# Turning the key rows' exponentials by DMA transposes instead of TensorE transposes

**Profile.** One profiled execution on the slowest core, in us unless ns is written; L12 is line 12 of the kernel. 1 busy time (PEld: TensorE's weight loads), 2 busy tenths in 40 slices (PEclk: granted clock), 3 DMA queues, 4 the chain that ended last, 5 costly groups with the idle time before them and its releaser, 6 DMA issues. The chain is left out here.

```text
span 3064.8 us, 45759 instructions
## 1 busy us (share of the span) xinstructions
PE 2877.8 (94%) x17600; PEld 1676.2 (55%) x17600; DVE 1586.2 (52%) x3444; ACT 972.4 (32%) x1541; POOL 159.2 (5%) x619
## 2 busy tenths in 40 slices
PE   3889899998989999899869999999999999999999
PEld 2666566566666566566434544545445445445444
DVE  5787878788787878878563222222222222222221
ACT  4554536365464545534351001011011010110110
POOL 0000000000000000000000000000000000000000
PEclk7999999999999999999979999999999999999999
DMA  7224234152422425124161111011011011011010
GB/s 277 75 97 173 83 112 171 70 206 76 164 112 87 170 96 206 49 97 165 55 213 56 42 42 55 28 56 56 28 56 56 28 56 56 28 56 49 35 42 28
DMA packets 58782, 276.35 MB, mean 90 GB/s; under 512 B 4611, under 2 KB 4611, under 8 KB 33539
## 3 DMA queue, kind: packets, MB, share of 16 engines
q1 hardware_dynamic: 58566, 273.33, 24.0%
HBM read 206.20 MB, written 67.11 MB: 89 GB/s over the span
## 5 line engine op out<-in xcount | busy, mean ns | idle before, releaser
L185 PE MATMUL bw_bank<-wt,lnT 128*128 128x512 f16 x4608 | 1013.1, 380 | 1.7 <-DVE wt L172 1.6
L185 PEld LDWEIGHTS bw_bank<-wt,lnT 128*128 128x128 f16 x4608 | 451.2, 98 | 536.7 <-DVE wt L172 3.7
L1246 DVE SCALAR_TENSOR_TENSOR xt<-bw_bank,unscale,xt 128x512 f32<-128x512 f32 x128 | 93.2, 749 | 895.1 <-PE bw_bank L1359 895.1
L185 PE MATMUL w_bank<-ctxN,probT 128*128 128x512 f16 x1536 | 339.0, 381 | 3.3 <-DVE xt L652 1.9
L185 PE MATMUL bw_bank<-w,lnT 128*128 128x512 f16 x1536 | 337.3, 379 | 0.0
L1229 ACT ACTIVATE lnT<-bt_bank 128x512 f16<-128x512 f32 x128 | 66.5, 603 | 662.5 <-PE bt_bank L1388 662.5
L185 PEld LDWEIGHTS w_bank<-ctxN,probT 128*128 128x128 f16 x1536 | 149.5, 98 | 200.0 <-DVE xt L652 15.6
L185 PEld LDWEIGHTS bw_bank<-w,lnT 128*128 128x128 f16 x1536 | 148.3, 98 | 174.1 <-issue 0.8
L185 PE MATMUL t_bank<-ctxT,ln3T 128*128 128x512 f16 x768 | 170.7, 379 | 4.7 <-DVE expT L642 2.8
L185 PE MATMUL t_bank<-w,ln3T 128*128 128x512 f16 x768 | 171.0, 379 | 4.0 <-DVE expT L642 4.0
L652 DVE TENSOR_TENSOR xt<-w_bank,xt 128x512 f32<-128x512 f32 x256 | 158.9, 682 | 2.7 <-PE w_bank L912 2.4
(11 more groups left out here) (160 smaller groups left out, 3373.4 us busy)
## 6 DMA issues: line engine op xcount, KB each, us to landing
xt<-x SPq DMA_DIRECT2D x64, 1024.0 KB, 7.0
crow<-c_rows SPq DMA_DIRECT2D x32, 1024.0 KB, 5.0
ctxN<-c_rows SPq DMA_DIRECT2D x32, 1024.0 KB, 5.3
x<-xt SPq DMA_DIRECT2D x32, 1024.0 KB, 4.6
out<-xt SPq DMA_DIRECT2D x32, 1024.0 KB, 5.5
w<-c_cols SPq DMA_DIRECT2D x16, 1024.0 KB, 9.0
ctxT<-c_cols SPq DMA_DIRECT2D x16, 1024.0 KB, 8.7
ln2T<-w SPq DMA_DIRECT2D x32, 512.0 KB, 6.0
```

The costliest lines, as they stand in the source:

```text
L185: last = nc.tensor.matmul(dst, left(hl, c), right(hr, c), start=(c == 0 and n == 0), stop=(stop and c == blocks - 1 and n == 2))
L1246: nc.vector.scalar_tensor_tensor(part, wbank.bank("main", slot, k)[:], unscale[:, 0:1], part, ALU.mult, ALU.add).then_inc(wbank.sem("main" ...
```

**Starting point.**

| | before |
|---|---|
| time, median of 3 runs | 3066.12 us |
| span of the profiled execution | 3064.8 us |
| TensorE busy | 2877.8 us (94%) |
| VectorE busy | 1586.2 us (52%) |
| ScalarE busy | 972.4 us (32%) |
| mean granted TensorE clock | 0.974 |
| DMA moved | 276.35 MB |

**Task.**

```python
x = x + _L0_xattn_ref(_layernorm(x), ctx, ctx)     # the change acts here
x = x + _L0_ffn_ref(_layernorm(x), route_w, A, Bw)
x = x + _L1_xattn_ref(_layernorm(x), ctx)
x = x + _L1_ffn_ref(_layernorm(x), W, b, A, B, gate_w, gate_b)

def _L0_xattn_ref(q, k, v):            # 8 heads, channels = 512 context rows of a batch
    ...
    qh = softmax(qh, axis=3)
    kh = softmax(kh, axis=1)           # along the 2048 positions
    kvs = einsum('bnhd,bnhe->bhde', kh, vh)
    out = einsum('bnhd,bhde->bnhe', qh, kvs)
    ...
```

**Change tried.** The exponentials are split into float16 halves from SBUF, in one instruction per half, into two new buffers. SyncE then issues one transposing transfer per half, from these buffers into expT, each with 16 as its semaphore count. The next load of crow waits for the two splits. The kvs product waits for both transfers; a transfer waits for the previous tile's kvs product. The stage "expT" leaves the ring of PSUM banks. SyncE's program is unrolled instead of looped, and the program is built with a smaller DMA scratch area.

```diff
+    exp_half = [sb("exp_high", [P, D], F16), sb("exp_low", [P, D], F16)]
...
-    T_STAGES = [("expT", 4, 1), ("scores", 1, -2), ...
+    T_STAGES = [("scores", 1, -2), ...
...
+    half_ready = [counted("exp_high_ready", [("exp", 1, 1)]), counted("exp_low_ready", [("exp", 1, 1)])]
+    turned = [counted("exp_high_turned", [("exp", 16, 1)]), counted("exp_low_turned", [("exp", 16, 1)])]
...  SyncE
                     if here(slot, 1):
-                        tbank.wait_read(sp, "expT", slot, 3)
+                        for h in range(2):
+                            sp.wait_ge(half_ready[h].sem, half_ready[h].after("exp", slot))
                     sp.dma_start(crow[:], c_rows[bass.ds(b * ROWS + j * P, P), :]).then_inc(c_loaded.sem, 16)
+                if here(slot, 1):
+                    if here(slot, 0):
+                        wbank.wait_filled(sp, "kvs", slot.back(1))
+                    for h in range(2):
+                        sp.wait_ge(half_ready[h].sem, half_ready[h].after("exp", slot))
+                        sp.dma_start_transpose(expT[:, h, :, :], exp_half[h][:]).then_inc(turned[h].sem, 16)
...
-            for s in range(first, TPB):
-                stages(Slot(s))
-            with sp.Fori(0, (batches - 2) // 2) as r:
-                for s in range(TPB, 3 * TPB):
-                    stages(Slot(s, r))
-            for s in range(tiles - TPB, tiles + 2):
+            for s in range(first, tiles + 2):
                 stages(Slot(s))
...  ScalarE
                 if here(slot, 1):
-                    high("expT", slot, expT, 4, scale=PS)
+                    act.wait_ge(cexp_ready.sem, cexp_ready.after("cexp", slot.back(1)))
+                    if here(slot, 0):
+                        act.wait_ge(turned[0].sem, turned[0].after("exp", slot.back(1)))
+                    nc.scalar.activation(exp_half[0][:], crow[:], ACT.Copy, scale=PS).then_inc(half_ready[0].sem, 1)
...  VectorE
                 if here(slot, 1):
-                    low("expT", slot, expT, 4, scale=PS)
+                    dve.wait_ge(half_ready[0].sem, half_ready[0].after("exp", slot))
+                    if here(slot, 0):
+                        dve.wait_ge(turned[1].sem, turned[1].after("exp", slot.back(1)))
+                    nc.vector.scalar_tensor_tensor(exp_half[1][:], crow[:], PS, exp_half[0][:], ALU.mult, ALU.subtract
+                                                   ).then_inc(half_ready[1].sem, 1)
...  TensorE
-                if here(slot, 1):
-                    pe.wait_ge(cexp_ready.sem, cexp_ready.after("cexp", slot.back(1)))
-                    transposed(tbank, "expT", slot, lambda c: crow[:, c * P:(c + 1) * P])
...
-                    tbank.wait_read(pe, "expT", slot, 3)
+                    for h in range(2):
+                        pe.wait_ge(turned[h].sem, turned[h].after("exp", slot))
...
-    nc = bacc.Bacc("TRN2", target_bir_lowering=False, num_devices=1)
+    nc = bacc.Bacc("TRN2", target_bir_lowering=False, num_devices=1, dynamic_dma_scratch_size=1024)
```

More of the change, by code:

```diff
@@ L294, in counted @@
         return Counted(sem(name), stages, tiles, per_round, first)
-    T_STAGES = [("expT", 4, 1), ("scores", 1, -2), ("whT", 1, -1), ("probT", 1, -2), ("ln2T", 4, 0), ("ln3T", 4, -1)]
+    T_STAGES = [("scores", 1, -2), ("whT", 1, -1), ("probT", 1, -2), ("ln2T", 4, 0), ("ln3T", 4, -1)]
     W_STAGES = [("down", 1, -1), ("num", 6, 0), ("attn1", 4, 0), ("kvs", 1, 1), ("up", 4, -1), ("pv", 4, -2)]
@@ L304, in pass_a @@
     pool_steps = counted("pool_steps", [("attn1", 2, 0), ("up", 3, -1), ("ln1", 2, 1)])
-    high_ready = counted("t_high", [("expT", 4, 1), ("probT", 1, -2), ("ln3T", 4, -1)])
+    half_ready = [counted("exp_high_ready", [("exp", 1, 1)]), counted("exp_low_ready", [("exp", 1, 1)])]
+    turned = [counted("exp_high_turned", [("exp", 16, 1)]), counted("exp_low_turned", [("exp", 16, 1)])]
+    high_ready = counted("t_high", [("probT", 1, -2), ("ln3T", 4, -1)])
     scan_loaded = counted("scan_loaded", [("scan", 16, 0)])
```

**Outcome.** Change in run time: +0.24%.

The changed kernel takes 3073.53 us (median of 15 runs, 3070.66 to 3080.39) against 3066.12 us before in the same comparison: ratio 1.0024, 95% interval 1.0017 to 1.0031. It is slower by 0.24%, where 1.0% faster was forecast; the time lies inside the range. The span of the profiled execution grew from 3064.8 to 3072.0 us, although TensorE's busy time fell by 45.3 us, from 2877.8 to 2832.5. In what follows, a turn is the transposing transfer of one half, a keys product is the product over the keys of one tile (the kvs product), and the third slot is the third of the four slots of a batch.

A forecast was written before the change was run, and what follows sets the result against it. TensorE was taken to bound the first half; 24 tiles at 1.75 us give 42 us, less about 10 us for waits, 32 us, so 3034 us, 8 times in 10 between 3012 and 3170 us.

The forecast's parts named there:

- the sum of the gain: First half, TensorE: 24 tiles save 1.75 us each by dropping 16 transposes, 42 us, less about 10 for waits: 32 us.
- about 10 us for waits that appear: First half: deduction from the 42 us saved on TensorE for new waits, leaving 32 us.
- the load of the next key rows: DMA queue: 1 MB issued ahead of both transposing transfers at about 807.6 us, landing in 5.0 us, by about 812.7.
- 1.5 were forecast: Steady state: both transposing transfers land at about 817.7 us, some 1.5 us before the product over the keys needs them.
- The strongest way to a slower kernel: Transposing transfers at half rate: pair ends 3.5 us late, some 66 us lost, about 3132 us; slower by over 0.2%: 0.40.
- the sum for the load and the pair: DMA queue: 5.0 us for the 1 MB load plus 5 us for two transposing transfers of 0.5 MB each.
- The steady gain: First half, TensorE: 1.75 us saved per tile in 24 of 32 tiles.
- almost nothing is won there: Third tile of each batch: TensorE already waits 0.62 us for VectorE, whose start hangs on the same routing product.
- the turn's lateness does not matter: Third tile of each batch: the load goes out later, at 851.17 us, but VectorE delays the product anyway.

**Why the prediction was wrong.**

The forecast was 3034 us, faster by 1.0%; the kernel measured 3073.5 us, slower by 0.24%.

**The main cause.** The change replaces 1.75 us of TensorE's work per tile by a way round through SyncE's queue that takes some 10 us from the low half's end to the landed turn, the transposing transfer (40.6 to 51.0 us in the first tile). In the first four tiles TensorE has no other work to fill this, and the way round stands on the chain of dependent steps: the fourth tile's product over the keys started at 163.4 us instead of 140.8, 22.6 us late. With only these four tiles transposed on TensorE again it started at 139.6 us. That kernel took 3066.5 us, because of stops in the second half that the kernel before and the changed one do not have; with 48 transposes that nobody reads at the start of TensorE's program the stops were gone and it took 3055.5 us, ratio 0.9968 to the kernel before, where the change as made has 1.0024.

**The step that failed.** The step was the sum of the gain: the prediction added up 24 tiles at 1.75 us, 42 us, less about 10 us for waits that appear. It treated the first tiles as steady state and never looked at the start, where waits and not work set the pace. In the traces the first four tiles, of which the sum counts three as winning 5.25 us, lost 22.6; the 28 later ones, counted with 36.75 us, won 18.3; 3.5 us were lost between the last tile's product over the keys and the second half. The 10 us for waits were thus too few for the start alone.

**What stands ahead in the queue.** The prediction let the load of the next key rows go out ahead of both turns and counted that as harmless. In the steady state it was: about 1.6 us were left where 1.5 were forecast. At the start it made most of the loss: with the turns issued ahead of that load, 14.3 of the 22.6 us came back and the kernel took 3059.3 us. The first turn's instruction was held 5.2 us behind a load of 1 MB, and 2.1 us with nothing ahead; the turned data were there 4.9 us after the low half was ready instead of 10.4.

**The rate of a turn.** The strongest way to a slower kernel named there, a pair of turns in 10 us at half the rate of a plain transfer, did not happen: with nothing ahead in the queue the pair took 7.2 us from the first one's issue to the second one's landing (38.3 to 45.5 us), where the sum had 5. That the sum for the load and the pair, 10.0 us, came out nearly exactly (818.5 to 828.6 us) is therefore in part luck: the pair was slower than assumed, and the load ahead of it added about 3 us and not 5. The low turn's instruction, right behind the high one's, held SyncE's queue for 1.99 us in the median; if that is taken for the transfer time, 0.5 MB in 1.99 us are about 263 GB/s. The Trainium skill gives 261 GB/s as the effective bandwidth of a transposing transfer with a non-contiguous middle dimension, and about 350 to 400 GB/s for the contiguous case ("DMA: Bandwidth & Descriptors", section "Latency and other measured facts"); the 263 lie at the first of these, and no run here shows the second.

**The steady gain.** The forecast gave 1.75 us to 24 tiles and nothing to 8. The size was right, the count was not: only two tiles of each batch won 1.75 us or so (23.7 us in 14 tiles). The first tile of a batch, in whose stretch VectorE splits the context columns, won about 0.7 (4.6 in 7), because TensorE's wait for VectorE there rose from 0.90 to 1.84 us.

**The third slot of each batch.** In this slot VectorE splits the context rows. The forecast was that almost nothing is won there because VectorE is late anyway, and that the turn's lateness does not matter. The first part held: TensorE's wait for VectorE rose from 0.5 or 0.6 us to 2.0 to 2.2. The second failed: the seven slots behind the first batch lost 10.0 us, 6.5 of them in the last batch, where the turn came 5.0 us after TensorE wanted it. With the tiles of these slots, too, on TensorE the kernel took 3039.1 us, ratio 0.9919, and the loss in them was gone. A second cost stood beside it: after the wait of over 2 us the granted clock was 0.50 to 0.60 of full speed, at or near the lower of its two levels, 1.2 GHz, in three of the seven slots, and the 16 transposes took 3.1 to 3.6 us instead of 1.97. When repeated products filled that wait, all seven took 1.97 us, but TensorE then waited for the turn instead, up to 8.0 us, and in the one execution with a trace the second half began no earlier.

**What was not to blame.** SyncE's unrolled program and the smaller DMA scratch area, without turns, took 3065.5 us against 3065.3. The small packets of the turns are no general cost: 21 tiles turned by DMA and 11 on TensorE made the fastest kernel.

**Left open.** Why a turning transfer's instruction is held until the loads ahead are largely through, while an ordinary load behind another is mostly issued in 0.3 to 1.2 us, was not tried; nor was whether the smaller DMA scratch area has a part in that hold, since every kernel with turns had it. The share of the slower clock was not separated from that of the late turn: the kernel with the repeated products took 3046.8 us, against 3055.5 without them and with the 48 unread transposes, but its one trace, of its slowest execution, shows no such gain.

**What to carry to other kernels.**

Work that is moved from a busy engine to a transfer shortens a kernel only where that engine is the one that waits for nothing: look at the start, at the batch edges and at the slots that another engine bounds, one by one, before a saving per tile is multiplied by all tiles. A transfer on the chain belongs ahead of the loads that only refill buffers, and the queue's earlier loads count as part of its latency. Mixed kernels are worth a try: here turning 21 of 32 tiles by DMA gained 0.8%, where turning all lost 0.24%.

**What the hardware showed that was not expected.**

- A turn of 128 x 2048 float16 moves in about 2,080 packets of some 250 bytes (133,114 packets and 33.5 MB more for 64 turns). The loads of the context columns took longer in kernels with turns, 9.8 to 10.6 us to landing in the median, against 8.7 and 9.0 in the two without; the context rows took 5.3 to 6.5 against 5.3 and 5.4.
- A high turn's instruction on SyncE's queue was held 1.5 to 11.2 us, by what stood ahead of it: 1.5 to 2.1 us with nothing (turns issued first, first three tiles), 5.2 behind 1 MB, 11.2 behind five loads of 1 MB.
- After TensorE idled 2.0 to 2.2 us in the third slot its granted clock was 0.50 to 0.60 of full speed, at or near the level of 1.2 GHz, in three slots and 1.00, 2.4 GHz, in four; in the kernel before, with waits of 0.5 to 0.6 us in that slot, the same transposes took 1.97 us in all seven.
- The same second half took some 15 us more when TensorE's code ahead of it was shorter by 48 transposes: five stops of 2.1 to 2.2 us at the back edges of its loop, that no engine or transfer ended, and slower products behind them (one product over 512 columns took 12.2 us instead of 10.5; granted clock 0.87 in that stretch). With those 48 added at the start the kernel took 3055.5 us instead of 3066.5, which is more than the 7.4 us by which the change itself moved the time. Totals of kernels with different code should be read beside the trace's stage times.
